# A transformer block on one core: cross attention with 1024-wide high and low parts, early context loads, X stored tile by tile, and expert results added by a gather

### Which function is being tuned?

```python
x = x + tanh(g_xattn[0]) * state_space_attention(layernorm(x), ...)      # not touched
# experts: 8 experts, top 2 of each token, mean of the two results
y = relu(einsum('bsd,edh->bseh', layernorm(x), W_e) + b_e)
x = x + tanh(g_ffn[0]) * take_along_axis(y, top2, axis=2).mean(axis=2)
# cross attention: 32 heads of width 32, 8 key groups, B = 2, S = 512 queries, T = 1024 keys
q = layernorm(x); k = v = ctx_1024
scores = einsum('bsgrd,btgd->bgrst', q, k) / sqrt(32) + mask
out = einsum('bgrst,btgd->bsgrd', softmax(scores), v)
x = x + tanh(g_xattn[1]) * out
x = x + tanh(g_ffn[1]) * fp8_mlp(layernorm(x), W0, b0, W1, b1)             # not touched
```

### Which lines change?

The high and the low part of the transposed probabilities are made by one 1024-wide instruction each instead of two 512-wide ones. The transposes now alternate between the bank pairs 2-3 and 4-5, and the scores use the single pair 0-1. The queries' transposes share the alternating pairs. The eight context tiles of the first batch get buffers of their own and are loaded before the last expert results are stored. X is stored tile by tile as attention finishes each tile, and the stage waits for these stores. The second expert result of each token tile is gathered with an add onto the first, after the first has landed, so VectorE adds once per tile.

```diff
+    rc = k.Region(q_at + NH1 * P * 4)
+    ctx0 = [rc.take(f"a_first_ctx{j}", [P, G1, HD1], F32) for j in range(KT1)]
+    ctx_of = lambda n: ctx0[n] if n < KT1 else ctx[n % 2]
...
+    turn_of = {("queries", 0, g): g for g in range(QG)}
+    for b in range(B):
+        for step in range(W + LAG):
+            if step < W and has_query(*place(b * W + step)):
+                n, h = place(b * W + step)
+                turn_of["queries", n + 1, h // (QH - 1)] = len(turn_of)
+            if step >= LAG:
+                turn_of["probs", b * W + step - LAG] = len(turn_of)
+    pair = lambda u: k.psum[:, 2 + 2 * (u % 2):4 + 2 * (u % 2), :]
+
     def sync(sp):
-        for n in range(B * KT1):
-            if n >= 2:
+        sp.wait_ge(k.s_expert_added, 4)
+        sp.dma_start(mask[:], a["mask"]).then_inc(s_in, 16)
+        for n in range(KT1, B * KT1):
+            if n >= KT1 + 2:
                 sp.wait_ge(s_kl, n - 1)
             sp.dma_start(ctx[n % 2][:], a["ctx"][n]).then_inc(s_ctx[n % 2], 16)
-            if n == KT1 - 1:
-                sp.wait_ge(k.s_expert_added, 4)
-                sp.dma_start(mask[:], a["mask"]).then_inc(s_in, 16)
+
+        for n in range(NT):
+            sp.wait_ge(s_add, 2 * n + 2)
+            sp.dma_start(k.outv[:, n, :], X[:, n]).then_inc(s_spill, 16)
+        sp.wait_ge(s_spill, 16 * NT)
+
+    def first_context(sp):
+        for n in range(KT1):
+            sp.dma_start(ctx0[n][:], a["ctx"][n]).then_inc(s_ctx0, 16)
 
...
-            for half, turned, done in ((0, s_t4, s_h4), (1, s_t5, s_h5)):
-                act.wait_ge(turned, w + 1)
-                act.activation(PTh[j][:, 4 * half:4 * half + 4, h % 2, :], bank[4 + half].rearrange("p (c q) -> p c q", q=P),
-                               ACT.Copy).then_inc(done, 1)
+            u = turn_of["probs", w]
+            act.wait_ge(s_tt, u + 1)
+            act.activation(PTh[j][:, :, h % 2, :], pair(u).rearrange("p b (c q) -> p (b c) q", q=P), ACT.Copy).then_inc(s_th, 1)
 
...
         def scores(w):
...
-            pe.wait_ge(s_m, u - 1)
+            if w:
+                pe.wait_ge(s_m, w)
             for half in range(2):
-                ins = pe.matmul(bank[2 * (u % 2) + half], qT[n % 2][:, h, :], kT[:, h // REP, 512 * half:512 * half + 512],
+                ins = pe.matmul(bank[half], qT[n % 2][:, h, :], kT[:, h // REP, 512 * half:512 * half + 512],
                                 start=True, stop=True)
             ins.then_inc(s_S, 1)
 
         def turn_probs(w):
-            n, h = place(w)
+            u = turn_of["probs", w]
             pe.wait_ge(s_p, w + 1)
-            for half in range(2):
-                if w >= 1:
-                    pe.wait_ge(s_c5 if half else s_c4, w)
-                for c in range(4):
-                    cols = slice((4 * half + c) * P, (4 * half + c + 1) * P)
-                    ins = pe.transpose(bank[4 + half][:, c * P:c * P + P], Pb[:, w % NPB, cols], k.ident[:])
-                ins.then_inc(s_t5 if half else s_t4, 1)
+            pe.wait_ge(s_tc, u - 1)
+            for c in range(KT1):
+                ins = pe.transpose(pair(u)[:, c // 4, c % 4 * P:c % 4 * P + P], Pb[:, w % NPB, c * P:c * P + P], k.ident[:])
+            ins.then_inc(s_tt, 1)
 
...
             n, p = divmod(q, NP)
             g = 2 * p // REP
             if part == 0:
-                pe.wait_ge(s_c4, 2 * q + 2)
-                pe.wait_ge(s_c5, 2 * q + 2)
+                pe.wait_ge(s_tc, turn_of["probs", 2 * q + 1] + 1)
...
         def mask_max(w):
             n, h = place(w)
-            u = use_s(n, h)
-            dve.wait_ge(s_S, u + 1)
+            dve.wait_ge(s_S, w + 1)
             if w >= NPB:
-                dve.wait_ge(s_t5, w - NPB + 1)
-            sc = k.psum[:, 2 * (u % 2):2 * (u % 2) + 2, :].rearrange("p b q -> p (b q)")
-            dve.tensor_tensor_reduce(Pb[:, w % NPB, :], sc, mask[:, n % TB], -1.0, 3e38, ALU.add, ALU.min,
-                                     smin[:, n % 2, h:h + 1]).then_inc(s_m, 1)
+                dve.wait_ge(s_tt, turn_of["probs", w - NPB] + 1)
+            dve.tensor_tensor_reduce(Pb[:, w % NPB, :], k.psum[:, 0:2, :].rearrange("p b q -> p (b q)"), mask[:, n % TB],
+                                     -1.0, 3e38, ALU.add, ALU.min, smin[:, n % 2, h:h + 1]).then_inc(s_m, 1)
 
         def low_probs(w):
             n, h = place(w)
             j = w // 2 % 2
-            for half, high, done in ((0, s_h4, s_c4), (1, s_h5, s_c5)):
-                dve.wait_ge(high, w + 1)
-                c = slice(4 * half, 4 * half + 4)
-                dve.tensor_tensor(PTl[j][:, c, h % 2, :], bank[4 + half].rearrange("p (c q) -> p c q", q=P),
-                                  PTh[j][:, c, h % 2, :].bitcast(F32), ALU.subtract).then_inc(done, 1)
+            u = turn_of["probs", w]
+            dve.wait_ge(s_th, w + 1)
+            dve.tensor_tensor(PTl[j][:, :, h % 2, :], pair(u).rearrange("p b (c q) -> p (b c) q", q=P),
+                              PTh[j][:, :, h % 2, :].bitcast(F32), ALU.subtract).then_inc(s_tc, 1)
 
...
+            sp.wait_ge(s_ht, 2 * NS)
+            sp.wait_ge(s_used, NU * (NS - 1) + 1)
+            nxt.first_context(sp)
             for j in range(NS - 3, NS):
                 store(j)
-            sp.wait_ge(s_used, NS * NU)
             nxt.sync(sp)
 
...
-            for t in range(NT):
-                for i in range(2):
-                    pool.indirect_dma_start(out=got[t][i][:], out_offset=None, in_=Ys,
-                                            in_offset=bass.IndirectOffsetOnAxis(sloti[:, i, t:t + 1], 0)
+            def gather(t, i):
+                if i:
+                    pool.wait_ge(s_got[t], 16)
+                    pool.indirect_dma_start(out=got[t][:], out_offset=None, in_=Ys,
+                                            in_offset=bass.IndirectOffsetOnAxis(sloti[:, 1, t:t + 1], 0),
+                                            compute_op=ALU.add).then_inc(s_got[t], 16)
+                else:
+                    pool.indirect_dma_start(out=got[t][:], out_offset=None, in_=Ys,
+                                            in_offset=bass.IndirectOffsetOnAxis(sloti[:, 0, t:t + 1], 0)
                                             ).then_inc(s_got[t], 16)
-                if t == 5:
+
+
+            for t in range(NT + 3):
+                if t < NT:
+                    gather(t, 0)
+                if t >= 3:
+                    gather(t - 3, 1)
+                if t == 8:
                     nxt.first_rstd(pool)
...
             for t in range(NT):
                 dve.wait_ge(s_got[t], 32)
-                for i in range(2):
-                    if i:
-                        dve.wait_ge(s_add, 2 * t + 1)
-                    dve.scalar_tensor_tensor(out=X[:, t], in0=got[t][i][:], scalar=half[:], in1=X[:, t],
-                                             op0=ALU.mult, op1=ALU.add).then_inc(s_add, 1)
-                dve.wait_ge(s_add, 2 * t + 2)
+                dve.scalar_tensor_tensor(out=X[:, t], in0=got[t][:], scalar=half[:], in1=X[:, t],
+                                         op0=ALU.mult, op1=ALU.add).then_inc(s_add, 1)
+                dve.wait_ge(s_add, t + 1)
                 for i in range(2):
                     ins = dve.bn_stats(k.stats[:, t, 6 * i:6 * i + 6], X[:, t, i * 512:i * 512 + 512])
...
-            sp.dma_start(k.outv, X[:]).then_inc(s_spill, 16)
...
-            sp.wait_ge(s_spill, 16)
...
-                    if t == 0:
-                        dve.wait_ge(s_spill, 16)
```

More of the change, by code:

```diff
@@ L1064, in cross_attention @@
     s_in = sem("a_mask_loaded")
+    s_ctx0 = sem("a_first_context_loaded")
     s_ctx = [sem(f"a_context_loaded{j}") for j in range(2)]
@@ L1068, in cross_attention @@
                          "a_q_hi a_q_lo").split()]
[L1069 to L1073, removed]
+    s_S, s_m, s_p, s_tt, s_th, s_tc, s_pv, s_ot, s_ob, s_ri, s_on, s_add = [
+        sem(n) for n in ("a_scores a_masked a_probs a_turned a_turned_hi a_turned_copied a_pv a_outputs_copied "
+                         "a_outputs_turned a_sums_inverted a_outputs_normed a_added").split()]
+    s_nst, s_spill = sem("a_next_stats"), sem("x_spilled")
     s_mv, s_ve, s_rs = sem("a_meanvar"), sem("a_var_plus_eps"), sem("a_rstd")
@@ L1076, in cross_attention @@
     QG = NH1 // QH
-    use_q = lambda n, g: n * (NH1 + QG) + (QH - 1) * (g + 1) + g + QG if n >= 0 else g
-    use_s = lambda n, h: n * (NH1 + QG) + h + (min(h // (QH - 1), QG) if n + 1 < NT else 0) + QG
     LAG = 3
@@ L1128, in keys @@
                 n = b * KT1 + t
-                act.wait_ge(s_ctx[t % 2], 16 * (n // 2 + 1))
+                if n < KT1:
+                    act.wait_ge(s_ctx0, 16 * KT1)
+                else:
+                    act.wait_ge(s_ctx[t % 2], 16 * (t // 2 + 1))
                 if t == 0 and b:
@@ L1133, in keys @@
                     act.wait_ge(s_kt, 2 * (n - 1))
-                act.activation(V[:, t, :, 0, :], ctx[t % 2][:], ACT.Copy)
```

(64 more changed lines are left out.)

### Where does the old version spend its time?

The page is one execution under the profiler, slowest core; times in us unless marked ns, Lnnn a source line. Parts: engine busy times, 40 slices in busy tenths (PEclk is TensorE's granted clock), DMA queues, the critical chain, the costliest instruction groups (busy, mean ns, idle before and its releaser), DMA issues. The chain is left out here.

```text
span 2708.4 us, 37723 instructions
## 1 busy us (share of the span) xinstructions
PE 2334.9 (86%) x12950; PEld 1849.1 (68%) x12950; DVE 2058.5 (76%) x3555; ACT 1825.7 (67%) x4187; POOL 238.5 (9%) x231
## 2 busy tenths in 40 slices
PE   6998889865399992899998999994289999999998
PEld 4665666632277772688887888883267778778777
DVE  4556666654488876899997999995987889888875
ACT  3566565642277762698887888895876767767754
POOL 1111111121200003010000101001300000000000
PEclk7689787767699995899998999997589999999999
DMA  8000000000665624000000000002000000000003
GB/s 314 1 1 1 1 1 1 1 0 2 250 224 181 216 100 182 1 1 1 1 1 13 1 1 1 1 2 78 8 24 20 20 20 24 20 20 24 20 8 125
DMA packets 33809, 129.67 MB, mean 48 GB/s; under 512 B 5354, under 2 KB 7427, under 8 KB 28948
## 3 DMA queue, kind: packets, MB, share of 16 engines
q1 hardware_dynamic: 29012, 110.48, 11.6%
q0 software_dynamic: 4608, 16.78, 1.6%
HBM read 161.33 MB, written 40.89 MB: 75 GB/s over the span
## 5 line engine op out<-in xcount | busy, mean ns | idle before, releaser
L1354 DVE CUSTOM_DVE_ANT_0 a_probs<-psum,mask 128x1024 f32<-128x1024 f32 x256 | 310.5, 1214 | 54.0 <-PE psum L1250 53.9
L1363 DVE TENSOR_TENSOR a_PT_lo<-psum,a_PT_hi 128x512 fp32r<-128x512 f32 x512 | 328.6, 683 | 14.4 <-ACT a_PT_hi L1165 14.3
L1165 ACT ACTIVATE a_PT_hi<-psum 128x512 fp32r<-128x512 f32 x512 | 277.4, 593 | 84.1 <-PE psum L1262 83.9
L1155 ACT ACTIVATE a_probs<-a_probs,a_smin 128x1024 f32<-128x1024 f32 x256 | 294.6, 1151 | 27.5 <-DVE a_smin L1354 27.5
L1262 PE MATMUL psum<-ident,a_probs 128*128 128x128 f32 x2048 | 277.8, 278 | 17.2 <-DVE a_PT_lo L1363 16.8
L1262 PEld LDWEIGHTS psum<-ident,a_probs 128*128 128x128 f32 x2048 | 234.0, 142 | 67.0 <-issue 34.9
L1279 PE MATMUL psum<-a_PT_hi,a_V 128*64 128x256 f32 x1024 | 278.3, 300 | 1.4 <-DVE a_PT_lo L1363 1.4
L1806 DVE TENSOR_TENSOR We_lo<-We_raw,We_hi 128x2048 fp32r<-128x2048 f32 x92 | 209.8, 2292 | 60.0 <-ACT We_hi L1640 59.9
L1279 PE MATMUL psum<-a_PT_lo,a_V 128*32 128x256 f32 x1024 | 236.3, 280 | 0.0
L1640 ACT ACTIVATE We_hi<-We_raw 128x2048 fp32r<-128x2048 f32 x92 | 176.1, 1918 | 78.1 <-PE psum L1709 54.8
L1963 ACT ACTIVATE f_v<-f_raw,f_inv 128x128 f32<-128x128 bf16 x512 | 156.1, 390 | 54.8 <-PE psum L2075 37.9
(11 more groups left out here) (296 smaller groups left out, 5268.8 us busy)
## 6 DMA issues: line engine op xcount, KB each, us to landing
We_raw<-in_we SPq DMA_DIRECT2D x92, 1024.0 KB
f_raw<-in_w SPq DMA_DIRECT2D x56, 256.0 KB, 2.6
e_hs<-e_slots SPq DMA_DIRECT2D x23, 512.0 KB, 3.4
e_results<-e_y SPq DMA_DIRECT2D x23, 512.0 KB, 2.6
X<-in_x SPq DMA_DIRECT2D x8, 512.0 KB, 8.3
out_x<-X SPq DMA_DIRECT2D x1, 4096.0 KB, 12.7
f_x<-out_x SPq DMA_DIRECT2D x8, 512.0 KB, 7.0
out_x<-f_x SPq DMA_DIRECT2D x8, 512.0 KB, 2.7
```

Source lines behind the costliest of these rows:

```text
L1155: act.activation(Pb[:, w % NPB, :], Pb[:, w % NPB, :], ACT.Exp, scale=-1.0, bias=smin[:, n % 2, h:h + 1], accum_out=rsum[:, n % 2, h:h + 1 ...
L1165: act.activation(PTh[j][:, 4 * half:4 * half + 4, h % 2, :], bank[4 + half].rearrange("p (c q) -> p c q", q=P), ACT.Copy).then_inc(done, 1)
L1354: dve.tensor_tensor_reduce(Pb[:, w % NPB, :], sc, mask[:, n % TB], -1.0, 3e38, ALU.add, ALU.min, smin[:, n % 2, h:h + 1]).then_inc(s_m, 1)
L1363: dve.tensor_tensor(PTl[j][:, c, h % 2, :], bank[4 + half].rearrange("p (c q) -> p c q", q=P), PTh[j][:, c, h % 2, :].bitcast(F32), ALU.su ...
```

### How long did it take before?

| | |
|---|---|
| median of 3 runs | 2705.68 us (2704.47 to 2709.49) |
| profiled execution | 2710.15 us, its span 2708.4 us |
| busy over the span | TensorE 86%, VectorE 76%, ScalarE 67% |
| 1050 to 1100 us | TensorE 12.96 us busy, VectorE 46.37, granted clock 0.50 |
| 1150 to 1200 us | TensorE 48.95 us busy, VectorE 45.57, ScalarE 45.26, granted clock 1.00 |
| 1870 to 1910 us | TensorE 6.80 us busy, VectorE 30.82, granted clock 0.50 |
| two heads of the loop | from the scores at 1117.31 to those at 1122.65: 5.34 us |
| store of all of X, 4 MB | 12.7 us from issue to landing |

### What was predicted before the run?

The prediction took VectorE to bound the first seam and TensorE the loop (48.95 us busy of 50). Its terms, -18 - 8 + 8 = -18 us, gave 2687 us, range 2669 to 2705.

### What happened to the run time?

Run time went up by 0.55%.

The changed kernel takes 2717.76 us (median of 10 runs, 2709.55 to 2725.06) beside 2701.92 us for the kernel before in the same comparison (10 runs, 2696.42 to 2709.49): ratio 1.0055, 95% interval 1.0036 to 1.0073. It is slower by about 16 us. The profiled execution took 2721.86 us (span 2720.1), 11.7 us over the span before.

| stretch | before | after | difference |
|---|---|---|---|
| start to the first masked head | 1093.40 | 1072.60 | -20.8 us |
| first to last masked head, 256 heads | 748.7 | 787.5 | +38.8 us |
| last masked head to the first piece of the MLP | 32.9 | 25.3 | -7.6 us |
| from there to the end | 833.4 | 834.7 | +1.3 us |

The account below looks back on a forecast made before the run.

Parts of the forecast that it names:

- The first seam: Last expert result to first masked head: about 11 us off by early loads, 10.4 by single adds, 3 given back; net -18 us.
- gathers that might hold VectorE up: Before the first masked head: each second gather starts only after its first has landed, estimated 3 us given back.
- The second seam: Last masked head to first MLP weight piece: most of the store of X moves under attention, estimated -8 us.
- The loop: Cross attention's 256 (tile, head) pairs: copies lose overlap, a chain of about 5.2 us barely fits 5.34; estimated +8 us.
- The reason given for +8 us: In the loop: extra VectorE work is no longer absorbed by a second score buffer, 8 tiles x 1 us.
- The strongest rival: Serial chain misses TensorE's pace by 0.15 us a head (+38), slow gathers take first seam's gain: 2736 us; slower overall 0.11.

### Why was the prediction wrong?

The main cause of the measured outcome is a wait of TensorE in the loop over the heads. A step of that loop is one head: TensorE makes its scores, transposes the probabilities of three heads before, and makes half of a product with the values; every second step it also turns outputs back. With 1024-wide parts, ScalarE starts a head's high part only after all eight transposes and VectorE the low part only after the whole high part, so the low part is ready 3.92 us after that head's step begins (1199.59 to 1203.51), and in every second step TensorE has nothing left to do but the product that needs it from 1203.22 on, 0.3 us earlier. Two heads took 5.62 us instead of 5.34, all 256 heads 787.5 us instead of 748.7. With only the order of the products changed, so that those with the high part come first and TensorE asks for the low part later, the heads took 755.3 us and the kernel 2679.5 us instead of 2717.8. So moving this wait alone gives back 32 of the 38.8 us. Most of the rest falls where the pipeline fills at the start of a batch: with the new seams and the old loop, one pair of score banks instead of two took 8.0 us more over all heads, nearly all of it there.

Step by step:

- The first seam, from the expert results to the first masked head, was forecast at -18 us, from context tiles loaded early (-11), one add per token tile instead of two (-10.4) and gathers that might hold VectorE up (+3). The first masked head came 20.8 us sooner. The first add came 13.9 us sooner, and the stretch from there to the first masked head shrank by 6.9 us, where the adds and the gathers together were forecast at 7.4. The waits of VectorE for gathers were 4.4 us in all. Right.
- The second seam, from the last masked head to the first piece of the MLP weights, was forecast at -8 us, from the store of X leaving the way of the first MLP weights. Measured -7.6 us: the wait for the first piece fell from 16.03 to 6.41 us, and the rest of the seam took some 2 us more. Right. A kernel with both seams and the old loop took 2673.3 us beside 2701.8, 28.6 us less, where the forecast terms gave 26.
- The loop was forecast at +8 us. It measured +38.8 us, and this term, the step that failed, turned a forecast gain of 18 us into a loss of 16. The prediction added up a chain of scores, transposes, high part, low part and mask, 5.2 us, and compared it with the 5.34 us of two heads. Its durations were nearly right: 1.03 us for the high part where it had 1.09, 1.22 for the low part where it had 1.28. But the chain was laid against one consumer only, the scores after next, which must wait for the mask. There it did fit: the mask was done at 1204.71 us and these scores began at 1205.21; the single pair of score banks alone cost 8.0 us over all heads, nearly all while the pipeline fills, and nothing in the steady loop (91.3 us per 32 heads with it and without it, with 512-wide parts). The consumer that comes earlier was left out: the product with the values of the next step. The steps alternate, 2.38 us and 3.24 us in the changed kernel, since the turning back of the outputs falls in every second one, and the wait of 0.34 us with it; the low part is made in the short step and used in the next, so it had that short step, not the mean of 2.67 us, to be ready.
- The reason given for +8 us, that statistics, norms and query copies on VectorE would no longer be absorbed, is not what cost the time: the steady loss is the same wait again and again, 106 times 0.4 us in the waits of TensorE's weight loads (43.1 us, against 1.8 before). That the one pair of score banks alone cost 8.0 us is no support for the term: it came while the pipeline fills, and the same size is luck.
- The strongest rival named a chain that misses TensorE's pace by 0.15 us a head, +38 us. It names the right kind of cause, and its size agrees in part by luck: a steady 32 heads lost 3.5 us, 0.11 us a head or 28 us over all heads, and the other 10 us or so of the 38.8 came with the filling, the change of batch and the end. It was joined to slow gathers, which did not come (the first seam kept its gain), and given too small a chance.

That TensorE bounds the loop fits the runs, and the shorter copies gained nothing by themselves, as forecast. The 1024-wide parts did save busy time: 312.9 us of VectorE instead of 328.6, 262.8 us of ScalarE instead of 277.4. Neither was the bound. The Trainium skill (VectorE: DVE Perf Modes, the section on the TRN2 errata) says that an operation with its source in SBUF pays a fixed extra latency, once for a large tile and once for each of many small ones. The low part reads one operand from SBUF and one from PSUM, and this trace agrees in direction: 1222 ns for 1024 elements and 683 ns for 512. The Trainium skill also has the other half (Perfetto Trace Analysis, Optimizing Scalar/DVE Operations): grouping helps a saturated engine, and "If Scalar/Vector aren't saturated, but are causing bubbles on other engines, breaking up instructions may allow work to be completed sooner." The run with the high part alone in halves agrees: 2673.0 us against 2717.8.

Two things lie outside this account. The kernels with the chain cut came out better than a return to the old loop: with both parts in halves on the new banks the steady 32 heads took 89.6 us, 1.8 less than before, so the alternating pairs of banks for the turned probabilities and the queries' transposes are a good part of the change, hidden by the widths. And the medians differ by 15.8 us where the two traces differ by 11.7; both lie within the interval of the ratio (9.7 to 19.7 us), and the cause of the rest is open.

### What carries over to other kernels?

Before two instructions are merged into one that is twice as wide, find out whether their engine or the chain through them sets the pace. Halves on two engines overlap like a pipeline, and one wide instruction on each puts the full lengths in series. Lay the new length against the consumer that asks first, in the shortest step of the schedule, not against the mean step. If the wide form is wanted, give the consumer work that needs only the first product of the chain, as here the products with the high part.

### What did the runs show of the hardware?

Gathers that add onto what lies on chip cost little here. GpSimd took 1605 ns (median) to issue one, against 963 ns for a plain gather of the same 512 KB, and the median from issue to landing over all 16 was 8.7 us against 6.8 us in the kernel before, with plain gathers only. Apart, the eight that add took 10.0 us (7.9 to 15.3) and the eight plain ones beside them 7.0 (4.4 to 9.1); how much of that is the add and how much the traffic of that moment is not shown. The view of all 16:

```profile
L1621 POOL DMA_INDIRECT e_got<-e_results,e_sloti x8: 937/963/1062, 1023.8 to 1040.5; - x8
L1617 POOL DMA_INDIRECT e_got<-e_results,e_sloti x8: 1539/1605/1832, 1029.0 to 1049.9; - x8
...
DMA to landing us min/median/max: 4.4/8.7/15.3
```

The eight adds cost GpSimd about 5 us more issue time and took about 10 us of work off VectorE, which was busy for 40.95 of the 44 us from 1050 to 1094 us before. VectorE waited 4.4 us for them, and the stretch from its first add to the first masked head went from 41.9 to 35.1 us.

A wide copy saves less than its own rows suggest: two 512-wide low parts of 683 ns each, run back to back, took 1.28 us together, since the second overlaps the end of the first, beside 1.22 us for one of 1024. The saving was 0.06 us a head, not 0.14.
